# Expert tiles of two sizes (31 of 256 rows, 9 of 128) in place of 39 of 256, and two steps of the first attention in another order

## The chip, the cores and the metric

The kernel runs on one core of a Trainium2 chip. The metric is the device time of one execution in microseconds (us); kernels are compared by the median of several runs.

## What is computed

One decoder layer in fp32 with the norm behind each part, for 16 sequences of 256 tokens with 256 features: banded attention, cross attention over the sequence's own keys and 77 of a context, and a mixture of 8 experts, of which each token uses two.

```python
x = _layernorm(x + _L0_attn_ref(x, L0_attn_Wqkv, L0_attn_Wproj, L0_attn_bproj), axis=-1)
x = _layernorm(x + _L0_xattn_ref(x, ctx_2048, L0_xattn_w_qkv, L0_xattn_w_proj, L0_xattn_b_proj), axis=-1)
x = _layernorm(x + _L0_ffn_ref(x, L0_ffn_router_w, L0_ffn_router_b, L0_ffn_gate_w, L0_ffn_up_w, L0_ffn_down_w), axis=-1)
# in _L0_ffn_ref: topv, topi = top_k(x @ router_w.T + router_b, 2); gates = softmax(topv); then for each expert e
w = jnp.sum(gates * (topi == e), axis=-1)
h = jax.nn.silu(jnp.einsum('bth,fh->btf', x, gw)) * jnp.einsum('bth,fh->btf', x, uw)      # F = 1024
y = jnp.einsum('btf,hf->bth', h, dw)
acc = acc + y * w[..., None]
```

## The kernel before

It has three blocks, one behind the other, each with its own instruction list per engine. The order on each engine is written out by hand; semaphores tie the engines together.

**First attention** (`first_attention`, tiles named `b_`) goes over 16 batches, one sequence each. TensorE's order within a batch is in its `step`: eight pairs of heads' scores, mixed with the maxima of the next batch, the projection of the one before, and so on. The pieces that matter here are `turn_x` (four transposes of the normed x of the batch before, which wait for ScalarE's `b_xn`), `weigh_unit(st, 1)` (16 matmuls of probabilities by values, `b_pv`), `own_values` (12 matmuls into `b_a`, values of the next batch) and `project_q` (12 matmuls into `b_m`, which wait for `low_x`). VectorE's order is a list `due` of pairs (number of maxima before it, piece): `low_x` subtracts the high part of the turned x (`b_xnT`), `turn_out`, `invert`, `divide` and `turn_back` finish a unit of heads.

**Second attention** (tiles `c_`) also routes: it computes each token's two experts, counts them, and scatters the rows of x (with token, expert and gate) to one region per expert in `scratch_xs` in HBM. Behind the last batch, VectorE's `plan` turns the counts into two small tables: for each tile the expert (`expert_of`) and the first row in `scratch_xs` (`row_of`). SyncE and ScalarE store rows of zeros behind each region's end.

**Experts** (tiles `e_`) works off 39 tiles of 256 rows (TM = 256 in TMT = 2 blocks of P = 128), since 8192 rows in 8 regions, each rounded up to 256, never need more. Each fp32 operand is split in a high part and a rest (`hi`, `lo`), both fp32r, and each product is made of three matmuls (hi hi, hi lo, lo hi). For tile s:

- SyncE (`load`) loads gate and up weights (`gu_raw`, 1 MB each, two buffers), the rows (`e_xs`) and the down weights (`wd_raw`, 1 MB, one buffer). The gate and up loads of tile s stand behind the down load of tile s - 1, and the down load of tile s waits until GpSimd has split tile s - 1's.
- TensorE (`tile`) computes in four quarters (g = 0 to 3, two of the eight blocks of F each) gate and up into `e_g` and `e_u`. The weights are the stationary operand and x, turned, 256 columns, the moving one, so the result lies with F on the partitions, as the down product needs it. Then it turns the next tile's x (`turn`, L1922, four transposes) and computes y from h (stationary) and the down weights (moving): for each quarter it waits for `h_split`.
- ScalarE takes silu of gate, rounds the next tile's weights to `gu_hi` (a quarter at a time), h to `e_h_hi`, x to `e_x_hi`, and drains y by the gate's scale (L2003).
- VectorE multiplies up by silu (`e_h`, L2040), subtracts for `gu_lo` (L2020), `e_h_lo` (L2045) and `e_x_lo` (L2025).
- GpSimd (`step`) splits the next tile's down weights (`split`, eight operations, L2103 and L2104), computes the gates (`gates`) and adds the y of the tile to the sum in HBM by two indirect DMAs (`add`, L2090).

The helper `steps` unrolls two tiles in front and one at the end and loops over pairs.

## Time and profile before

| | |
|---|---|
| three runs | 1591.52, 1595.22, 1608.21 us |
| median | 1595.22 us |
| the profiled execution | 1594.1 us, its span 1592.3 us |
| mean granted TensorE clock | 0.955 |
| instructions | 40297 |

The span runs from the first to the last instruction of the profiled execution; the time around it is 1.8 us. Times in the rows below are from the start of that span. PE is TensorE's matmuls, PEld its weight loads, DVE VectorE, ACT ScalarE, POOL GpSimd, SP SyncE; a q behind an engine's name means that it issues or waits there.

### The profile page before, as it was taken

How to read it: one execution, taken by the hardware profiler on the slowest of the kernel's cores; microseconds unless marked ns; L12 is line 12 of the kernel's file. 1: busy time of each engine (PE TensorE's matmuls, PEld its weight loads, DVE VectorE, ACT ScalarE, POOL GpSimd, SP SyncE). 2: the span in 40 equal slices, each digit the busy share in tenths (PEclk: the TensorE clock that was granted, in tenths of full speed). 3: DMA queues.
4: the chain of work that ended last, by engine and by line, in shares of the span. 5: the costliest groups of instructions: out<-in, count | busy, mean ns of one | idle time of the engine just before them, and what ended most of it. 6: DMA issues, size and time to landing. Idle time of an engine off the chain costs nothing. (4 is left out here: it accounts for less than half of the span.)

```text
span 1592.3 us, 40297 instructions
## 1 busy us (share of the span) xinstructions
PE 1430.4 (90%) x12956; PEld 1221.2 (77%) x12956; DVE 1103.0 (69%) x2472; ACT 823.8 (52%) x1584; POOL 938.1 (59%) x1203
## 2 busy tenths in 40 slices
PE   4788989899879999999993899999999999999991
PEld 3677878787655555555552899999999999999991
DVE  3567676666668888888873666776776776677663
ACT  1344444444426566656661555555555555555554
POOL 5244444344211243233244699899899899989984
PEclk7899999999979999999996899999999999999996
DMA  8246564655734644444423575675676666566546
GB/s 195 78 121 155 130 157 122 157 136 135 167 101 137 201 142 142 136 135 148 135 67 107 201 229 188 229 229 187 222 230 195 209 229 208 188 239 219 185 128 222
DMA packets 198457, 268.31 MB, mean 169 GB/s; under 512 B 37664, under 2 KB 166128, under 8 KB 183408
## 3 DMA queue, kind: packets, MB, share of 16 engines
q1 hardware_dynamic: 181213, 246.76, 50.0%
q0 software_dynamic: 14304, 18.75, 5.6%
q10 hardware_dynamic: 2867, 1.88, 0.6%
q8 instruction: 39, 0.64, 0.2%
q14 instruction: 34, 0.28, 0.1%
HBM read 188.70 MB, written 52.65 MB: 152 GB/s over the span
## 5 line engine op out<-in xcount | busy, mean ns | idle before, releaser
L2020 DVE TENSOR_TENSOR gu_lo<-gu_raw,gu_hi 128x1024 fp32r<-128x1024 f32 x156 | 208.1, 1335 | 54.3 <-ACT gu_hi L1972 54.3
L2104 POOL TENSOR_TENSOR e_wd<-wd_raw,e_wd 128x512 fp32r<-128x512 f32 x156 | 235.9, 1512 | 12.7
L1525 DVE TENSOR_REDUCE nm<-c_sm 128x1 f32<-128x333 f32 x468 | 219.4, 485 | 23.5 <-PE c_sm L1266 22.3
L1972 ACT CAST gu_hi<-gu_raw 128x1024 fp32r<-128x1024 f32 x156 | 163.9, 1052 | 123.0 <-PE e_u L1941 102.7
L2040 DVE TENSOR_TENSOR e_h<-e_u,e_silu 128x512 f32<-128x512 f32 x156 | 107.1, 687 | 162.5 <-PE e_u L1941 160.5
L1454 ACT ACTIVATE c_pm<-c_st 128x512 f32<-128x512 f32 x256 | 138.8, 594 | 107.3 <-PE c_st L1279 106.8
L2090 POOL DMA_INDIRECT scratch_sum<-e_y,e_home x78 | 166.4, 2133 | 44.0 <-issue 31.2
L1957 PE MATMUL e_y<-e_wd,e_h_hi 128*128 128x256 f32 x624 | 180.0, 288 | 0.0
L1959 PE MATMUL e_y<-e_wd,e_h_lo 128*128 128x256 f32 x624 | 176.2, 282 | 0.0
L1939 PE MATMUL e_g<-e_x_hi,gu_hi 128*128 128x256 f32 x624 | 174.5, 280 | 1.4 <-DVE e_x_lo L2025 1.4
L1958 PE MATMUL e_y<-e_wd,e_h_hi 128*128 128x256 f32 x624 | 175.5, 281 | 0.0
L1940 PE MATMUL e_g<-e_x_lo,gu_hi 128*128 128x256 f32 x624 | 174.4, 280 | 0.0
L1941 PE MATMUL e_g<-e_x_hi,gu_lo 128*128 128x256 f32 x624 | 174.3, 279 | 0.0
L1941 PE MATMUL e_u<-e_x_hi,gu_lo 128*128 128x256 f32 x624 | 174.2, 279 | 0.0
L1940 PE MATMUL e_u<-e_x_lo,gu_hi 128*128 128x256 f32 x624 | 174.1, 279 | 0.0
L1939 PE MATMUL e_u<-e_x_hi,gu_hi 128*128 128x256 f32 x624 | 174.1, 279 | 0.0
L1266 PE MATMUL c_sm<-ks,qs 96*128 96x333 bf16 x468 | 144.3, 314 | 19.5 <-DVE nm L1525 18.1
L2045 DVE TENSOR_TENSOR e_h_lo<-e_h,e_h_hi 128x512 fp32r<-128x512 f32 x156 | 148.4, 951 | 2.7 <-ACT e_h_hi L1995 2.7
L831 DVE TENSOR_REDUCE b_nm<-b_sm 128x2 f32<-128x272 f32 x256 | 108.7, 431 | 57.3 <-PE b_sm L459 54.9
L2103 POOL CAST e_wd<-wd_raw 128x512 fp32r<-128x512 f32 x156 | 136.4, 875 | 5.1 <-DMA wd_raw<-in_wd 4.9
L705 ACT ACTIVATE b_pm<-b_st 128x272 f32<-128x272 f32 x256 | 93.8, 396 | 76.6 <-PE b_st L476 74.4
L1939 PEld LDWEIGHTS e_g<-e_x_hi,gu_hi 128*128 128x128 f32 x624 | 119.0, 191 | 1.8 <-DVE e_x_lo L2025 1.8
(235 smaller groups left out, 4044.8 us busy)
## 6 DMA issues: line engine op xcount, KB each, us to landing
gu_raw<-in_wg SPq DMA_DIRECT2D x39, 1024.0 KB, 7.0
gu_raw<-in_wu SPq DMA_DIRECT2D x39, 1024.0 KB, 9.9
wd_raw<-in_wd SPq DMA_DIRECT2D x39, 1024.0 KB
qs<-b_own SPq DMA_DIRECT2D x192, 64.0 KB, 2.7
ks<-b_own SPq DMA_DIRECT2D x180, 64.0 KB, 2.8
e_xs<-scratch_xs SPq DMA_DIRECT2D x39, 260.0 KB, 9.6
ks<-scratch_k SPq DMA_DIRECT2D x64, 124.9 KB, 2.4
scratch_q<-planes SPq DMA_DIRECT2D x16, 384.0 KB, 3.0
```

Source lines behind the costliest of these rows:

```text
L1525: nc.vector.reduce_max(nm[:, st.par, n // TT, n % TT:n % TT + 1], sm_bank[n % sms][:, 0:NK], AX.X, negate=True).then_inc(sm_drained, 1)
L1939: nc.tensor.matmul(out, hi, x_hi[:, k], start=(k == 0), stop=False)
L1940: nc.tensor.matmul(out, hi, x_lo[:, k], start=False, stop=False)
L1941: last = nc.tensor.matmul(out, lo, x_hi[:, k], start=False, stop=(k == KT - 1))
L1957: nc.tensor.matmul(out, hi, wd[:, st.par, m, 0], start=(m == 0), stop=False)
L1958: nc.tensor.matmul(out, hi, wd[:, st.par, m, 1], start=False, stop=False)
L1959: last = nc.tensor.matmul(out, lo, wd[:, st.par, m, 0], start=False, stop=(m == FM - 1))
L1972: nc.scalar.copy(gu_hi[:, :, :, cut], gu_raw[:, st.par, :, :, cut]).then_inc(gu_high, 1)
L2020: nc.vector.tensor_tensor(gu_lo[:, :, :, cut], gu_raw[:, st.par, :, :, cut], gu_hi[:, :, :, cut], ALU.subtract).then_inc(gu_split, 1)
L2045: nc.vector.tensor_tensor(h_lo[:, g * MM:(g + 1) * MM], h[:, g % 2], h_hi[:, g * MM:(g + 1) * MM], ALU.subtract).then_inc(h_split, 1)
L2090: pool.indirect_dma_start(out=hbm["sum"], out_offset=bass.IndirectOffsetOnAxis(ap=home[:, st.par, t:t + 1], axis=0), in_=y[:, st.par, t], ...
L2104: nc.gpsimd.tensor_tensor(wd[:, st.par, cut, 1], wd_raw[:, cut], wd[:, st.par, cut, 0], ALU.subtract).then_inc(wd_split, 1)
```

## The change

The expert stage has 31 full tiles of 256 rows and 9 small ones of 128. Which tile is small is fixed by a list; the tables of `plan` say which rows go there. The first region's first 128 rows are tile 0. The loop's body is now ten tiles, run three times.

```diff
-NTILE = (2 * B * N + NE * (TM - 1)) // TM
+FULL, SMALL = TM // P, 1
+FRONT = (SMALL, FULL, FULL, SMALL, FULL)
+TURN = (FULL, FULL, FULL, SMALL, FULL, FULL, FULL, FULL, SMALL, FULL)
+TURNS = 3
+BACK = (FULL, FULL, SMALL, FULL, FULL)
+FORMS = FRONT + TURN * TURNS + BACK
+NTILE = len(FORMS)
```

In a small tile TensorE uses x as the stationary operand and the weights as the moving one, 256 columns. So gate and up come out with the rows on the partitions, and h is turned by TensorE, two blocks for each quarter, into a bank of PSUM of its own or into the second y bank; ScalarE and VectorE split it from there, a quarter later than in a full tile.

```diff
+            def turn_h(st, g):
+                if g >= 2:
+                    pe.wait_ge(h_split, st.s * MP + (g - 1))
+                elif g == 1:
+                    pe.wait_ge(y_ready, st.blocks)
+                pe.wait_ge(h_ready, st.s * MP + (g + 1))
+                for m in range(MM):
+                    last = nc.tensor.transpose(h_bank[g % 2][:, m * P:(m + 1) * P], h[:, g % 2, 0, m * P:(m + 1) * P],
+                                               const[:, IDENT:IDENT + P])
+                last.then_inc(h_turned, 1)
+
+            def small_tile(st):
+                pe.wait_ge(x_split, st.s + 1)
+                for g in range(MP):
+                    if st.since(1) or g >= 2:
+                        pe.wait_ge(h_ready, st.s * MP + (g - 1))
+                    pe.wait_ge(gu_split, st.s * MP + (g + 1))
+                    for i, bank in enumerate((g_bank, u_bank)):
+                        out = bank[g % 2][:, 0:MM * P]
+                        for k in range(KT):
+                            hi, lo = (a[:, i, k, g * MM * P:(g + 1) * MM * P] for a in (gu_hi, gu_lo))
+                            nc.tensor.matmul(out, x_hi[:, k, 0:P], hi, start=(k == 0), stop=False)
+                            nc.tensor.matmul(out, x_hi[:, k, 0:P], lo, start=False, stop=False)
+                            last = nc.tensor.matmul(out, x_lo[:, k, 0:P], hi, start=False, stop=(k == KT - 1))
+                        last.then_inc(gu_filled, 1)
+                    if g >= 1:
+                        turn_h(st, g - 1)
+                turn(st.following())
+                turn_h(st, MP - 1)
+                pe.wait_ge(wd_split, st.s * WDQ + WDQ)
+                # one block of y: for each quarter a wait for h_split, then 2 x 3 matmuls of 256 columns
```

On VectorE a small tile's operations over h have 256 elements, and `e_h_lo` of a quarter stands behind the next quarter's `e_h` (ScalarE's order is changed in the same way); the weights' split keeps its size.

```diff
+            def h_part(st, g):
+                dve.wait_ge(h_high, st.s * MP + (g + 1))
+                cut = slice(g * MM, (g + 1) * MM)
+                if st.parts == SMALL:
+                    nc.vector.tensor_tensor(h_lo[:, cut, 0:P], h_bank[g % 2][:, 0:MM * P].rearrange("p (m t) -> p m t", m=MM),
+                                            h_hi[:, cut, 0:P], ALU.subtract).then_inc(h_split, 1)
...
+                    if lag and g >= 1:
+                        h_part(st, g - 1)
                     if st.before(NTILE - 1):
-                        gu_part(following(st), g)
-                    dve.wait_ge(h_high, st.s * MP + (g + 1))
...
+                        gu_part(st.following(), g)
+                    if not lag:
+                        h_part(st, g)
```

SyncE's and GpSimd's order is kept. A small tile loads one block of rows, has one gate operation and one indirect DMA; its weights are loaded and split as a full tile's. The down weights' raw buffer is one, as before:

```diff
-                for t in range(TMT):
-                    pool.wait_ge(y_ready, st.s * TMT + (t + 1))
+                for t in range(st.parts):
+                    pool.wait_ge(y_ready, st.blocks + (t + 1))
```

`plan` works over 16 segments (8 regions in full tiles, and what is left of each in small ones) in place of 8. It has these lines more, and `c_past` and its companions grow from 39 x 8 to 40 x 16 elements:

```diff
+                chain.link(nc.vector.tensor_tensor(filled[:, NE:SEGS], filled[:, NE:SEGS], filled[:, 0:NE], ALU.subtract))
+                chain.link(nc.vector.tensor_scalar(beyond[:], ends[:, NE - 1:NE], -float(NFULL), 0.0, ALU.add, ALU.max))
+                chain.link(nc.vector.tensor_tensor(item[:], beyond[:].to_broadcast([P, NTILE]),
+                                                   const[:, SPLIT:SPLIT + NTILE], ALU.min))
+                chain.link(nc.vector.tensor_tensor(item[:], const[:, PLACE:PLACE + NTILE], item[:], ALU.subtract))
```

In the first attention one piece moves on TensorE and one on VectorE:

```diff
-                tail(turn_x, st)
                 weigh_unit(st, 1)
+                tail(turn_x, st)
                 ahead(own_values, st, 1)
...
-                       (16, tail, low_x, st), (16, turn_out, st, 1), (16, invert, st, 1), (16, divide, st, 1),
+                       (16, turn_out, st, 1), (16, invert, st, 1), (16, tail, low_x, st), (16, divide, st, 1),
```

TensorE in the first attention, where the scores of heads 8 to 11 are done; `b_m1` is where x is turned to, `b_pv` unit 1's product, `b_a` the next batch's values. Before:

```order
L459 MATMUL b_sm1<-ks,qs 128x136 x2
L556 MATMUL b_m1<-consts,b_xn 128x128 x4
L492 MATMUL b_pv<-b_pm,va 32x136 x8
L405 MATMUL b_a<-gu_hi 128x256
L405 MATMUL b_a<-gu_lo,gu_hi 128x256
```

and now:

```order
L516 MATMUL b_sm1<-ks,qs 128x136 x2
L549 MATMUL b_pv<-b_pm,va 32x136 x8
L613 MATMUL b_m1<-consts,b_xn 128x128 x4
L462 MATMUL b_a<-gu_hi 128x256
L462 MATMUL b_a<-gu_lo,gu_hi 128x256
```

The transposes, which wait for `b_xn`, have changed places with the product of unit 1.

VectorE in the expert stage, the first tile, behind the three parts of `gu_lo` that belong to it. Before:

```order
L2040 TENSOR_TENSOR e_h<-e_u0,e_silu 128x512
L2020 TENSOR_TENSOR gu_lo<-gu_raw,gu_hi 128x4x256
L2045 TENSOR_TENSOR e_h_lo<-e_h,e_h_hi 128x512
L2040 TENSOR_TENSOR e_h<-e_u1,e_silu 128x512
L2020 TENSOR_TENSOR gu_lo<-gu_raw,gu_hi 128x4x256
```

and now, in the small tile that has its place:

```order
L2198 TENSOR_TENSOR e_h<-e_u0,e_silu 128x256
L2167 TENSOR_TENSOR gu_lo<-gu_raw,gu_hi 128x4x256
L2198 TENSOR_TENSOR e_h<-e_u1,e_silu 128x256
L2185 TENSOR_TENSOR e_h_lo<-e_turned,e_h_hi 128x2x128
L2167 TENSOR_TENSOR gu_lo<-gu_raw,gu_hi 128x4x256
L2198 TENSOR_TENSOR e_h<-e_u0,e_silu 128x256
L2185 TENSOR_TENSOR e_h_lo<-e_y1,e_h_hi 128x2x128
```

`e_h_lo` has moved behind the next quarter's `e_h` and reads PSUM (`e_turned`, `e_y1`) in place of `e_h`; `gu_lo` is what it was.

TensorE at the end of that small tile's last gate and up quarter:

```order
L2039 MATMUL e_u1<-gu_hi,e_x_lo 128x256
L2023 MATMUL e_turned<-consts,e_h 128x128 x2
L2009 MATMUL e_t<-consts,e_xs 128x128 x4
L2023 MATMUL e_y1<-consts,e_h 128x128 x2
L2053 MATMUL e_y0<-e_wd,e_h_hi 128x256
```

Before, the transposes into `e_t` stood alone between the last up matmul and the first down matmul; now the turning of h's third and fourth quarters stands on both sides of them.

## Rows read from the trace of the kernel before

**Rows 1.** The page, section 1: busy us, share of the span, instructions.

```profile
PE 1430.4 (90%) x12956; PEld 1221.2 (77%) x12956; DVE 1103.0 (69%) x2472; ACT 823.8 (52%) x1584; POOL 938.1 (59%) x1203
```

**Rows 2.** Windows: length, busy us of PE, PEld, DVE, ACT, POOL; PEclk, DMA, GB/s.

```profile
1120.00:1160.00 40.00, 40.00 (x344) 40.00 (x343) 29.10 (x31) 21.97 (x35) 36.65 (x34) 1.00 0.68 225
```

**Rows 3.** The chain that ended last (start, us, what), then TensorE's timeline at 1300.

```profile
897.79 0.44 PE e_t L1922 x4
...
1536.77 0.44 PE e_t L1922 x4
...
1300.40 0.28 PE L1939 MATMUL e_g<-e_x_hi,gu_hi 128*128 128x256 f32 x1
```

**Rows 4.** VectorE's timeline, one expert tile.

```profile
1303.61 0.69 DVE L2040 TENSOR_TENSOR e_h<-e_u,e_silu 128x512 f32<-128x512 f32 x1 [4.20 <-PE e_u L1941]
1304.60 1.23 DVE L2020 TENSOR_TENSOR gu_lo<-gu_raw,gu_hi 128x1024 fp32r<-128x1024 f32 x1 [0.30 <-ACT gu_hi L1972]
1305.75 0.68 DVE L2045 TENSOR_TENSOR e_h_lo<-e_h,e_h_hi 128x512 fp32r<-128x512 f32 x1
...
1313.00 1.55 DVE L2020 TENSOR_TENSOR gu_lo<-gu_raw,gu_hi 128x1024 fp32r<-128x1024 f32 x1 [0.24 <-ACT gu_hi L1972]
1314.48 1.77 DVE L2045 TENSOR_TENSOR e_h_lo<-e_h,e_h_hi 128x512 fp32r<-128x512 f32 x1
...
L2040 DVE TENSOR_TENSOR e_h<-e_u,e_silu 128x512 f32<-128x512 f32 x156 | 107.1, 687 | 162.5 <-PE e_u L1941 160.5
```

**Rows 5.** GpSimd's timeline, starts of four splits, and the page's row of the scatters.

```profile
916.40 1.49 POOL L2103 CAST e_wd<-wd_raw 128x512 fp32r<-128x512 f32 x1
...
932.77 1.21 POOL L2103 CAST e_wd<-wd_raw 128x512 fp32r<-128x512 f32 x1
...
1294.82 1.20 POOL L2103 CAST e_wd<-wd_raw 128x512 fp32r<-128x512 f32 x1
...
1312.26 1.20 POOL L2103 CAST e_wd<-wd_raw 128x512 fp32r<-128x512 f32 x1
...
L2090 POOL DMA_INDIRECT scratch_sum<-e_y,e_home x78 | 166.4, 2133 | 44.0 <-issue 31.2
```

**Rows 6.** SyncE's timeline, and the page's row of the up loads (last: us to landing).

```profile
1304.53 0.33 SPq L1904 DMA_DIRECT2D wd_raw<-in_wd  x1
...
gu_raw<-in_wu SPq DMA_DIRECT2D x39, 1024.0 KB, 9.9
```

**Rows 7.** ScalarE's timeline, the same expert tile.

```profile
1300.24 0.84 ACT L2003 ACTIVATE e_y<-e_y,e_gate 128x256 f32<-128x256 f32 x2 [3.82 <-PE e_y L1959]
...
1303.52 1.05 ACT L1972 CAST gu_hi<-gu_raw 128x1024 fp32r<-128x1024 f32 x1 [0.82 <-PE e_u L1941]
```

**Rows 8.** First attention, timeline of TensorE and VectorE in one batch.

```profile
288.10 0.66 PE L556 MATMUL b_m<-consts,b_xn 128*128 128x128 f32 x4 [0.85 <-ACT b_xn L747]
288.68 0.70 PE L492 MATMUL b_pv<-b_pm,va 128*32 128x136 f32 x16
289.31 0.39 PE L405 MATMUL b_a<-gu_hi 128*128 128x256 f32 x1
289.41 0.69 DVE L912 TENSOR_TENSOR b_xnT<-b_m,b_xnT 128x512 fp32r<-128x512 f32 x1 [1.59 <-ACT b_xnT L719]
```

**Rows 9.** First attention, another batch: TensorE's transposes, and the window around them.

```profile
261.50 1.12 PE L556 MATMUL b_m<-consts,b_xn 128*128 128x128 f32 x4 [0.91 <-ACT b_xn L747]
...
250.00:275.00 25.00, 22.76 (x230) 19.02 (x229) 16.06 (x44) 10.65 (x27) 10.98 (x17) 0.93 0.56 139
```

**Rows 10.** The plan on VectorE, and the first row of the expert block.

```profile
862.98 0.48 DVE L1672 TENSOR_TENSOR c_past<-consts,c_ends 128x312 f32<-128x312 f32 x1
...
866.14 0.17 DVE L1684 CAST row_of<-c_rowf 1x39 int32<-1x39 f32 x1
...
878.56 0.38 SPq L1885 DMA_DIRECT2D e_xs<-scratch_xs  x1
```

**Rows 11.** VectorE's timeline, the first expert tile.

```profile
883.73 6.01 DVE L2020 TENSOR_TENSOR gu_lo<-gu_raw,gu_hi 128x1024 fp32r<-128x1024 f32 x3 [0.26 <-ACT gu_hi L1972]
```

More of the change, by code:

```diff
@@ L91, in steps, with __init__, following, through_last_but_one @@
         body(Step(s, s % lanes, s // lanes, s, s))
+class Tile(Step):
+    def __init__(self, s, at, low, high, half, parts, blocks, smalls):
+        super().__init__(s, at % 2, half, low, high)
+        self.at, self.parts, self.blocks, self.smalls = at, parts, blocks, smalls
+    def following(self):
+        return Tile(self.s + 1, self.at + 1, self.low + 1, self.high + 1, self.half + self.par, FORMS[self.at + 1],
+                    self.blocks + self.parts, self.smalls + (self.parts == SMALL))
+    def through_last_but_one(self):
+        return self.blocks - FORMS[self.at - 1]
+def tiles(eng, body, chain=None, per_turn=0):
+    F, T = len(FRONT), len(TURN)
+    def one(at, i=None):
+        blocks, smalls = sum(FORMS[:at]), FORMS[:at].count(SMALL)
+        if i is None:
+            body(Tile(at, at, at, at, at // 2, FORMS[at], blocks, smalls))
+        else:
+            body(Tile(i * T + at, at, at, at + (TURNS - 1) * T, i * (T // 2) + at // 2, FORMS[at],
+                      i * sum(TURN) + blocks, i * TURN.count(SMALL) + smalls))
+    for at in range(F):
+        one(at)
+    start = chain.at if chain else 0
+    with eng.Fori(0, TURNS) as i:
+        if chain:
+            chain.at, chain.inside = i * per_turn + start, 0
+        for at in range(F, F + T):
+            one(at, i)
+        if chain:
+            assert chain.inside == per_turn, chain.inside
+    if chain:
+        chain.at, chain.inside = start + TURNS * per_turn, None
+    for at in range(F + T * TURNS, NTILE):
+        one(at)
 def alone(eng):
@@ L1129, in second_attention @@
         base = kept["count"]
[L1130 to L1136 removed]
+        over = sb("over", [P, SEGS, LEVELS])
+        filled = sb("filled", [P, SEGS])
+        below = sb("below", [P, SEGS, SEGS])
+        ends = sb("ends", [P, SEGS])
+        skip = sb("skip", [1, SEGS])
+        beyond = sb("beyond", [P, 1])
+        item = sb("item", [P, NTILE])
+        later = sb("later", [P, NTILE])
+        wrap = sb("wrap", [P, NTILE])
+        past = sb("past", [P, NTILE, SEGS])
+        past2 = sb("past2", [1, NTILE, SEGS])
         rowf = sb("rowf", [1, NTILE])
@@ L1847, in experts @@
         t_bank = bank("t")
+        h_bank = [bank("turned"), y_bank[1]]
         gu_loaded, wd_loaded = kept["gu_loaded"], kept["wd_loaded"]
@@ L1905, in load @@
                     "a p n -> p (a n)")).then_inc(wd_loaded, 16)
-            steps(sp, load, total=NTILE, front=2, back=1)
-            sp.wait_ge(added, NTILE * TMT * 16)
+            tiles(sp, load)
+            sp.wait_ge(added, sum(FORMS) * 16)
             for i in range(ROUNDS):
@@ L1961, in tile @@
                                     last.then_inc(y_filled, 1)
-            steps(pe, tile, total=NTILE, front=2, back=1)
+            tiles(pe, tile)
         @block.scalar
@@ L2105, in split @@
                                             ).then_inc(wd_split, 1)
-            gates(Step(0, 0, 0, 0, 0))
-            split(Step(0, 0, 0, 0, 0))
+            gates(first)
+            split(first)
             def step(st):
                 if st.before(NTILE - 1):
-                    split(following(st))
-                    gates(following(st))
+                    split(st.following())
+                    gates(st.following())
                 add(st)
-            steps(pool, step, chain=chain, per_pair=4 + 2 * WDQ, total=NTILE, front=2, back=1)
-            pool.wait_ge(added, NTILE * TMT * 16)
+            tiles(pool, step, chain=chain, per_turn=len(TURN) * (2 + WDQ))
+            pool.wait_ge(added, sum(FORMS) * 16)
             chain.link(nc.gpsimd.memset(power[:], -0.5))
```

179 lines of the change are left out of this document (117 added, 62 removed).

## Prediction

> **What bounds the kernel now.** I read the page first: TensorE is busy 90% of the span, and VectorE, the next of them, 69% [rows 1]. Then I read windows of 40 us over the expert stage, which takes the last 700 us: TensorE 40.00 of 40.00 us busy at the full granted clock, VectorE 29, ScalarE 22, GpSimd 36.6 [rows 2]. The chain that ended last gives the beat: the four transposes of x stand once in each tile, from 897.79 to 1536.77 us in 38 rows, so a tile takes 638.98 / 37 = 17.27 us [rows 3]. A tile is 144 matmuls of 256 columns and the transposes (0.44), so a matmul is issued every (17.27 - 0.44) / 144 = 0.117 us. 39 tiles at 17.27 are 673 of the 1592 us.
>
> TensorE is not alone. I take one tile, whose gate and up matmuls start at 1300.40 (call that T; [rows 3]), and read the others against it. VectorE does e_h, gu_lo, e_h_lo four times and e_x_lo once [rows 4]. It starts at T + 3.2, after a wait of 4.20, and its last e_h_lo ends at T + 15.9, when the last quarter of the down matmuls (T + 16.0) is due: it has nearly no slack. GpSimd runs without a wait for anyone: the split of the down weights starts at 1294.82, gates and two scatters follow, the next split starts at 1312.26, a cycle of 17.44 [rows 5]. SyncE waits for the end of the split and issues the next down load at 1304.53; so the split ends at T + 4.1 and is wanted at T + 11.8, 7.5 us in hand. Behind that load it issues gate and up of the tile after next; up goes out 1.9 later and lands 9.9 after its issue, at T + 16 [rows 6], and ScalarE wants it at T + 17.3 + 3.1: 4.4 in hand.
>
> **The change, part by part.** *Fewer rows.* 31 full tiles in place of 39: 8 x 17.27 = 138.2 us go.
>
> *Nine small tiles come.* TensorE's own work in one is 48 gate and up matmuls and 24 down matmuls of 256 columns, 8 transposes of h and the next x: 72 x 0.117 + 12 x 0.11 = 9.7 us. But VectorE still has the whole weights to subtract. Per small tile: gu_lo 4 x 1.25 = 5.0 [rows 4], e_h and e_h_lo 8 times with 256 elements, e_x_lo 0.68. No row has these two at 256; the bounds are half of e_h's 0.69 (0.35) and the whole 0.69. I take 0.43, near the lower end, since ScalarE drains 256 elements of PSUM in 0.84 / 2 [rows 7]. Sum 5.0 + 3.4 + 0.7 = 9.1 us, against 9.7 for TensorE, and now each waits for the other within a quarter.
>
> The walk, from a small tile's first matmul: a quarter's 12 matmuls end at 1.4; e_h starts 0.4 later (in the row's tile the quarter of 24 matmuls ends at T + 2.8 and e_h starts at T + 3.2), gu_hi runs 1.7 to 2.8 (1.05, [rows 7]), and gu_lo cannot start sooner. From there VectorE goes back to back in its new order (gu_lo, e_h, e_h_lo of the quarter before): gu_lo 0 ends 4.0, e_h 1 at 4.4, e_h_lo 0 at 4.9, gu_lo 1 at 6.1, e_h 2 at 6.5, e_h_lo 1 at 7.0, gu_lo 2 at 8.2, e_h 3 at 8.6. TensorE turns quarter 3 at 8.9 to 9.1 and only then may start the down matmuls: 24 x 0.117 = 2.8, to 11.9. VectorE meanwhile ends e_h_lo 3 at 10.7 and e_x_lo at 11.4, in time. So 11.9 us, with TensorE idle 2.2 of them.
>
> Three things come on top. (a) GpSimd lengthens VectorE: e_h_lo takes 0.68, but 1.77 where the new split starts, and gu_lo 1.55 in place of 1.23 [rows 4]. In the small tile only gu_lo 0 meets the end of a split: 0.3 to 0.8, I take 0.5. (b) The tile behind. The next split starts one full cycle after the last, at the small tile's T + 11.7, ends near 21.5, and is wanted at 12.4 + 11.8 = 24.2, so TensorE does not wait; the cycle after it has one scatter less (2.13, [rows 5]) and one gate operation less, some 14.9, and brings GpSimd back. The up weights for two tiles on land at 16 and are wanted at 12.4 + 3.1 = 15.5; half a us late, and VectorE makes up about 0.8 a tile. But half of that split now runs beside VectorE's busy quarters. I take 0.5, bounds 0 and 3 (two quarters at the worst lengthenings, 2 x (0.8 + 1.1), less 0.8). (c) TensorE's clock. Right after a wait of 0.91 us the four transposes took 1.12 in place of 0.66 us [rows 8, 9]: the half clock, and the window of 25 us around it has a granted clock of 0.93, which is 1.75 us of matmuls lost at most [rows 9]. The small tile has a wait of 1.3 to 1.5 us. Not all waits do it: 4 of the 16 batches of the first attention have such slow transposes. A quarter of nine at up to 1.75 us is 0.4 a tile, bounds 0 and 1.75. Together 13.3 us; nine are 119.7.
>
> Expert stage: -138.2 + 119.7 = **-18.5 us**. At 11.9 a tile it would be -31.1, at 16.1 it would be zero with the next part counted.
>
> A rule weighed. Over all 156 of them e_h, which reads PSUM, takes 0.687 us in the mean, as in the row of the tile, while e_h_lo with both inputs in SBUF goes from 0.68 to 1.77 [rows 4]. The Trainium skill, "GPSIMD Engine Reference", section Key points, has GpSimd contend with VectorE operations that read two SBUF inputs. By that rule the small tile's e_h_lo, which now reads the turned bank in PSUM, can't be lengthened, as in the sum; without it two of the four could be, by 1.1 each, or 20 us over nine tiles.
>
> *First attention.* TensorE waits 0.85 us for xn, turns x (0.66), then weighs unit 1 (0.63 to its successor's start) [rows 8]. Put ahead, the weighing fits into the wait: own_values starts at 288.7 in place of 289.31. VectorE's turn_out and invert move into its own wait of 1.59 in front of low_x, so low_x ends at 290.1 as before; project_q can start at 290.4 with the handoff, and starts at 290.85 now. So 0.45 us a batch in 14 batches, 6.3 us (own_values' 12 matmuls end at 289.31 + 1.5 now), provided that the rest of a batch keeps TensorE's pace (VectorE's waits behind it end on TensorE or ScalarE behind it). With less idle time some of the three half-clock stretches of the loop may go too, 0.5 (the transposes' own loss) to 1.75 each. Bounds: 0 (each batch is caught by a later wait) and 6.3 + 5.2 = 11.5. I take **-7 us**.
>
> *The plan.* The chain of small VectorE operations behind the last batch ends at 866.3 now. It gets ten more, and four go from 312 to 640 elements, each 0.48 now [rows 10]: 10 x 0.2 + 4 x (0.48 to 0.5, by elements) + 0.5 for the three that double = 4.5 us, to 870.8. Its cover is what the next block waits for, the stores of zeros and the last scatters: its first row stands at 878.56, 12 us behind the chain's end, so nothing is added; without that cover it would be 4.5. *The first tile* is small: its x lands a little sooner, then it is bound by gu_lo (three in 6.01 us beside GpSimd's first split, [rows 11]) as before; it saves about what the others save. *The last tile* is full as before. The 8 transposes of h and the wait for the y bank inside turn_h are in the walk; y was drained at T + 0.9 and is asked for at 4.5.
>
> Sum: 1594.1 - 18.5 - 7 = 1568.6 us for the profiled run. The median of the runs before lies 1.1 above it (1595.2), so **1570 us**. One per cent, 16 us, is about what a measurement here can tell from no change.
>
> **The rivals.** *TensorE and VectorE alone set the small tile* (11.9 to 12.4), and the attention gives all it can: 1594.1 - 138.2 + 9 x 12.1 - 9.5 = 1555 us. For it: the walk. Against: GpSimd has no gap anywhere in the stage.
>
> *GpSimd becomes the bound.* Its cycle is 17.44 in the rows, 17.27 in the mean as it keeps step, and 14.9 for a small tile; four and one are 84.0 to 84.7, against 4 x 17.27 + 13.3 = 82.4 for TensorE. Then each group of five costs 1.6 to 2.3 more, and eight groups 13 to 18 us: 1583 to 1588. Against it: from the split at 916.40 to the one at 932.77, where it was behind, a cycle took 16.37 [rows 5], so it can catch up, 0.9 a tile.
>
> *Half clock in every small tile*: 1.75 in place of 0.4, 12 us more: 1582.
>
> *Slower than before.* GpSimd's split and VectorE's subtractions fall on top of one another for good, once the fixed phase between them (the split lies in VectorE's wait of 4.2 us) is broken. The price is in the first tile: 2.0 us a gu_lo in place of 1.23 [rows 11]. Then a small tile takes 11.9 + 4 x 0.8 = 15.1 and the tile behind it another 3: 18.1, and nine are 163; 1594.1 - 138.2 + 163 - 7 = 1612. It decides from 16.1 us a small tile. Against it: three full tiles follow each small one, and the rows show GpSimd returning into phase within one or two tiles.
>
> **How the numbers follow.** Forecast 0.48 (1560 to 1576), the better case 0.17, GpSimd or clock 0.27 (1576 to 1589, where they come in part or in full), slower 0.08. The range takes in the better case's far end and the third: 1551 to 1588. Faster by over 1% means below 1579: 0.48 + 0.17 + a fifth of 0.27 = 0.70; slower by over 1% (above 1611) 0.07; the rest, 0.23, within.
>
> **What would show it.** Transposes of x 17.1 to 17.5 us apart in full tiles and 12 to 14.5 at positions 0, 3, 8, ... 37; VectorE without gaps in small tiles, the last turning of h at T + 9; e_h_lo there 0.4 us, never above 0.6; GpSimd's waits on wd_raw near nothing; first attention with no wait before turn_x above 0.3. Wrong if small tiles take over 15 us, if full tiles behind them grow by more than 2, or if TensorE still waits 0.8 us ahead of turn_x.

## The result, and the profile after

The changed kernel takes 1579.75 us (median of 11 runs, 1575.95 to 1582.73); the kernel before, on the same chip, 1603.12 (11 runs, 1584.7 to 1610.05). The ratio is 0.9865, with a 95% interval of 0.9839 to 0.9891: 17 to 26 us less. The profiled execution has a span of 1578.5 us. Two rows of its page: the busy line (section 1), and the engines' shares of the chain that ended last (section 4).

```profile
PE 1387.7 (88%) x12510; PEld 1172.5 (74%) x12510; DVE 1094.3 (69%) x2497; ACT 815.7 (52%) x1590; POOL 938.5 (59%) x1200
...
POOL 28%; issue 7%; DMA 6%; PE 2%; ACT 1%; POOLq 1%; DVE 0%; SPq 0%; ACTq 0%; DVEq 0%
```

And a window over the expert stage (its length, busy us of PE, PEld, DVE, ACT, POOL; PEclk, DMA, GB/s):

```profile
870.00:1545.00 675.00, 635.86 (x5308) 627.59 (x5308) 452.86 (x518) 367.49 (x587) 601.28 (x575) 0.98 0.63 209
```

TensorE lost 42.7 us of work [rows 1], yet the span is 13.8 us shorter. In [rows 2] it had no idle time; now it idles 39 of 675 us in the expert stage, and the chain that ended last runs through GpSimd (28%), no longer through TensorE's tiles (43% of the span before, the pieces of [rows 3]). By the first and last matmul of each stage:

| | before | after | forecast |
|---|---|---|---|
| first attention, us | 468.0 | 453.3 | -7 |
| second attention | 385.9 | 386.2 | 0 |
| from there to the first expert matmul | 22.8 | 21.8 | 0 |
| expert stage | 676.5 | 678.0 | -18.5 |

So in this pair of executions the whole difference is in the attention, and the expert stage gave nothing. The pair's spans differ by 13.8 us, and the medians by 17 to 26: the profiled execution of the kernel before was one of its faster ones (1594.1 us, against its median of 1603.12). The stage's tiles, from first matmul to first matmul: the small ones 16.8 (tile 0), 13.2, 14.7, 13.3, 13.8, 11.7, 11.8, 11.7 and 13.3 us; the full ones 18.0 in the mean of 31, against 17.27 before. Most are 16.9 to 17.6; the long ones stand behind small ones (1: 19.5, 4: 19.1, 9: 18.0, 14: 23.3, 24: 19.4, 34: 19.4, 38: 19.1; 14 and 24 hold a gap of 4.25 and 2.33 us at their end, told below, so that without it they took 19.0 and 17.0) and at 15 (21.0) and 25 (19.2).

**A small tile and the tile behind it.** Tile 8 is small and starts at 1004.69, tile 9 at 1019.38. VectorE's timeline of both:

```profile
1007.80 1.85 DVE L2167 TENSOR_TENSOR gu_lo<-gu_raw,gu_hi 128x1024 fp32r<-128x1024 f32 x1 [0.98 <-ACT gu_hi L2104]
1009.57 0.41 DVE L2198 TENSOR_TENSOR e_h<-e_u,e_silu 128x256 f32<-128x256 f32 x1
1009.91 0.41 DVE L2185 TENSOR_TENSOR e_h_lo<-e_turned,e_h_hi 128x256 fp32r<-128x256 f32 x1
1010.24 2.34 DVE L2167 TENSOR_TENSOR gu_lo<-gu_raw,gu_hi 128x1024 fp32r<-128x1024 f32 x1
...
1013.17 1.21 DVE L2167 TENSOR_TENSOR gu_lo<-gu_raw,gu_hi 128x1024 fp32r<-128x1024 f32 x1
...
1025.57 1.41 DVE L2167 TENSOR_TENSOR gu_lo<-gu_raw,gu_hi 128x1024 fp32r<-128x1024 f32 x1 [2.46 <-ACT gu_hi L2104]
```

It goes back to back through the small tile, as the walk had it, and `e_h_lo` from the PSUM bank takes 0.41. But two of its `gu_lo` are lengthened (1.85 and 2.34, the last two 1.21), since GpSimd's split of the down weights lasts to T + 6.8 here (T is again the tile's first matmul). The last turning of h starts at 1014.86, T + 10.2, and not at T + 9. In the tile behind, `gu_lo` waits for `gu_hi`. Why, the timelines of GpSimd (the last operation of the split), SyncE and ScalarE show:

```profile
1010.20 1.30 POOL L2267 TENSOR_TENSOR e_wd<-wd_raw,e_wd 128x512 fp32r<-128x512 f32 x1
...
1011.53 0.33 SPq L1991 DMA_DIRECT2D wd_raw<-in_wd  x1
1012.76 0.33 SPq L1981 DMA_DIRECT2D gu_raw<-in_wg  x1
1013.19 0.38 SPq L1981 DMA_DIRECT2D gu_raw<-in_wu  x1
...
1024.47 1.06 ACT L2104 CAST gu_hi<-gu_raw 128x1024 fp32r<-128x1024 f32 x1 [2.84 <-DMA gu_raw<-in_wu]
```

The split ends, the next down load goes out (1011.53), and only behind it, on the same queue, the up load of the tile after next (1013.19). It is there 11.3 us later, 2.84 us late for ScalarE. Two groups of the waits over the stage (us in total, times, longest):

```profile
ACT gu_hi L2104 <- DMA gu_raw<-in_wu: 22.2, 9, 3.9
...
PE e_y L2023 <- DVE e_h L2198: 13.3, 13, 2.1
```

**Where GpSimd stands.** The split is no slower here than before (8.4 to 9.6 us for tiles 3 to 15, 9.7 before). For tile 8, as for most of them, it starts later, 2.6 to 2.8 us ahead of the tile's first matmul in place of 5.6. The start of tile 8's split in the changed kernel (T = 1004.69), and of one split in e1, whose expert stage is that of the kernel before (T = 1219.13, tile 20):

```profile
1002.14 1.19 POOL L2266 CAST e_wd<-wd_raw 128x512 fp32r<-128x512 f32 x1
...
1216.37 1.20 POOL L2103 CAST e_wd<-wd_raw 128x512 fp32r<-128x512 f32 x1
```

So the small tiles do not make this phase. With 39 full tiles the stage ran in it in all five other profiles that leave the casts on GpSimd (e1, e4 up to its first way back, e10, e11, e12), at 17.1 and 17.5 us a tile; the earlier phase of [rows 5], with the split's end at T + 4.1, stands only in the one profile that the prediction read. What the small tiles add is that GpSimd cannot hold its place. From the split at 948.89 its cycles are 19.00, 17.11, 17.14, 15.40 and 15.08 us, 83.7 for four full tiles and a small one, without a gap of note. In the long one the gate operations take 4.6 us, beside VectorE's busy quarters, in place of 2.8.

**Tiles 15 and 25.** Tile 15's first gate matmul starts 4.25 us behind the last down matmul of tile 14, after a wait for nothing that the profile shows. The same stands ahead of tile 25 with 2.33 us. Both are where the loop of ten tiles goes back to its top. The DMA queues of the trace show what is loaded there. From 955 to 1545 us the two queues that it calls "instruction" moved nothing in the kernel before; in the changed kernel they moved (packets, MB, share):

```profile
q8 instruction: 42, 0.69, 0.5%
q14 instruction: 33, 0.27, 0.1%
```

Three of these packets fall between 1121.0 and 1124.9 us, in the gap itself. The two matmuls around it:

```profile
1120.72 0.28 PE L2091 MATMUL e_y<-e_wd,e_h_lo 128*128 128x256 f32 x1
1124.97 0.58 PE L2071 MATMUL e_g<-e_x_hi,gu_hi 128*128 128x256 f32 x1 [3.97 <-issue]
```

From within this gap on the granted clock is at the half (1.2 GHz) for 6.8 us. GpSimd, whose own stop of this kind was shorter there (2.46 us), is behind it ahead of its old place: its split of the next tile's weights, which used to start 14.3 us behind a tile's first matmul (2.8 ahead of the next one's), starts 4.8 to 8.8 behind it, in VectorE's busy quarters, and most of its eight operations take 1.6 us in place of pairs of 0.6 and 1.3. But for tiles 24 and 25 that state lasts until tile 28, with full tiles of 17.5 to 17.9.

**First attention.** The wait ahead of the turning of x was 0.85 us [rows 8]; it is 0.22 now:

```profile
281.63 0.66 PE L613 MATMUL b_m<-consts,b_xn 128*128 128x128 f32 x4 [0.22 <-ACT b_xn L804]
```

The usual batch (median of the 15 distances between the starts of that turning) takes 24.60 us in place of 25.27, and the three batches of 26.6 us in the loop, each with a half-clock stretch like that of [rows 9], are gone.

### The profile page after: what moved, and what is told of

It reads as the page before. It is cut to its first block and busy times, and to the rows that moved or that the text cites. A ratio compares the mean times of both kernels' runs of the same rounds, so it can differ in the third digit from the quotient of the medians.

```text
span 1578.5 us, 38927 instructions
## 1 busy us (share of the span) xinstructions
PE 1387.7 (88%) x12510; PEld 1172.5 (74%) x12510; DVE 1094.3 (69%) x2497; ACT 815.7 (52%) x1590; POOL 938.5 (59%) x1200
## 5 line engine op out<-in xcount | busy, mean ns | idle before, releaser
L2198 DVE TENSOR_TENSOR e_h<-e_u,e_silu 128x512 f32<-128x512 f32 (+1 forms) x160 | 99.6, 623 | 177.4 <-PE e_u L2073 148.8
L2071 PE MATMUL e_g<-e_x_hi,gu_hi 128*128 128x256 f32 x496 | 139.9, 282 | 15.2 <-DVE e_h L2198 9.2
L2089 PE MATMUL e_y<-e_wd,e_h_hi 128*128 128x256 f32 x496 | 143.8, 290 | 2.9 <-DVE e_h_lo L2188 2.9
L2091 PE MATMUL e_y<-e_wd,e_h_lo 128*128 128x256 f32 x496 | 140.1, 283 | 0.0
L2090 PE MATMUL e_y<-e_wd,e_h_hi 128*128 128x256 f32 x496 | 139.6, 281 | 0.0
L2073 PE MATMUL e_u<-e_x_hi,gu_lo 128*128 128x256 f32 x496 | 139.0, 280 | 0.0
L2072 PE MATMUL e_u<-e_x_lo,gu_hi 128*128 128x256 f32 x496 | 138.9, 280 | 0.0
L2071 PE MATMUL e_u<-e_x_hi,gu_hi 128*128 128x256 f32 x496 | 138.9, 280 | 0.0
L2072 PE MATMUL e_g<-e_x_lo,gu_hi 128*128 128x256 f32 x496 | 138.8, 280 | 0.0
L2073 PE MATMUL e_g<-e_x_hi,gu_lo 128*128 128x256 f32 x496 | 138.6, 279 | 0.0
L2188 DVE TENSOR_TENSOR e_h_lo<-e_h,e_h_hi 128x512 fp32r<-128x512 f32 x124 | 113.3, 914 | 2.8 <-ACT e_h_hi L2122 2.8
```

The costliest lines, as they stand in the source:

```text
L2071: nc.tensor.matmul(out, hi, x_hi[:, k], start=(k == 0), stop=False)
L2072: nc.tensor.matmul(out, hi, x_lo[:, k], start=False, stop=False)
L2073: last = nc.tensor.matmul(out, lo, x_hi[:, k], start=False, stop=(k == KT - 1))
L2089: nc.tensor.matmul(out, hi, wd[:, st.par, m, 0], start=(m == 0), stop=False)
L2091: last = nc.tensor.matmul(out, lo, wd[:, st.par, m, 0], start=False, stop=(m == FM - 1))
```

## The experiments

All medians and ratios are against runs of the kernel before on the same chip; "stage" is the expert stage of the profiled execution, 676.5 us before and 678.0 in the changed kernel. Six profiles with 39 tiles in loops of two or none gave 676.0 to 681.8, so 3 us of stage are no finding. e5 to e8 have four runs each, e3 seven, the others 10 or 12; e10 to e12 have one.

| kernel | median, us | ratio (95%) | stage, us |
|---|---|---|---|
| e1 before, attention moves | 1590.7 | 0.9942 (0.9909 to 0.9976) | 679.9 |
| e2 gate and up loads first | 1605.1 | 1.0023 (0.9995 to 1.0051) | 704.2 |
| e3 changed, no loop | 1585.8 | 0.9905 (0.9871 to 0.9939) | 670.7 |
| e4 before, ten tiles in the body | 1616.2 | 1.0097 (1.0070 to 1.0124) | 695.6 |
| e5 changed, again | 1586.3 | 0.9884 (0.9847 to 0.9921) | 674.2 |
| e6 changed, casts on ScalarE | 1548.6 | 0.9648 (0.9611 to 0.9684) | 639.2 |
| e7 the same, no loop | 1544.6 | 0.9623 (0.9586 to 0.9661) | 636.0 |
| e8 before, both | 1587.7 | 0.9884 (0.9840 to 0.9929) | 676.0 |
| e9 changed, two raw buffers | 1598.0 | 0.9959 (0.9925 to 0.9993) | 693.5 |

### e1: the attention's moves alone

```diff
+                weigh_unit(st, 1)
                 tail(turn_x, st)
-                weigh_unit(st, 1)
...
-                       (16, tail, low_x, st), (16, turn_out, st, 1), (16, invert, st, 1), (16, divide, st, 1),
+                       (16, turn_out, st, 1), (16, invert, st, 1), (16, tail, low_x, st), (16, divide, st, 1),
```

> The kernel before (39 tiles of 256 rows) with the two moves in the first attention alone. Theory A: the whole difference of the first attention between the two profiles, 14.7 us, comes from the two moves: 14 to 15 us less than before (ratio 0.991). Theory B: the moves are worth the 7 us of the prediction, and the rest was a different number of half-clock stretches in the two profiled executions: 7 us less (ratio 0.9955), first attention 461 to 466 us long.

The first attention took 453.5 us and its usual batch 24.60, as in the changed kernel: theory A by the profile. By the ratio it is 9.3 us, with 4 to 15 inside the interval. The size moves a little from one execution to the next, and the last batches show more or less half clock in each: the stage took 465.5 to 468.3 us in three profiles with the old order and 452.0 to 459.1 in nine with the new one, means 467.3 and 456.3. So the moves are worth 11 us, between the two theories, and about half of the changed kernel's gain.

### e10 and e11: one move each

> The kernel before with TensorE's move alone (weigh_unit 1 ahead of turn_x). The usual batch of the first attention takes 25.27 us before and 24.60 with both moves. Theory A: TensorE's move fills the wait for xn and gives nearly all of it: 24.6 to 24.8. Theory B: low_x on VectorE stands late behind it and both are needed: 25.0 or more.

> The kernel before with VectorE's move alone (turn_out and invert of unit 1 ahead of low_x). Theory A: VectorE waited there anyway for the turned x, so the move alone changes nothing or makes low_x a little later: 25.2 to 25.5 us a batch. Theory B: it releases a later wait of TensorE: 24.9 or less.

One execution each. TensorE's move alone: 25.06 us a batch, 463.2 us for the first attention; VectorE's alone: 25.34 and 468.1. Before is 25.27, both are 24.60. Theory B holds for e10, by little, and A for e11: with TensorE's move alone its wait ahead of the turning shrinks just as much (to 0.22 us), but the batch gains 0.21 of 0.67 us. That `low_x`, still ahead of the work on unit 1, holds the rest back fits this, but is not shown. TensorE's move pays in full only with VectorE's, which alone gives nothing.

### e2: gate and up loads ahead of the wait for the split

```diff
+                if st.before(NTILE - 1):
+                    gate_up(st.following())
+                e = sp.value_load(expert_of[0:1, bass.ds(st.s, 1)], min_val=0, max_val=NE - 1)
                 if st.since(1):
                     sp.wait_ge(wd_split, st.s * WDQ)
```

`gate_up` is the gate and up part of `load`, taken out of it with its wait for `gu_split`.

> The changed kernel, but SyncE issues the gate and up loads of tile s + 1 ahead of its wait for the split of tile s - 1 (they stood behind the down load of tile s, which waits for that split). Theory A, late up weights: full tiles behind a small one are 19.1 to 19.5 us long because their first gu_hi waits for the up weights; with these early, they go back to 17.1 to 17.3, which is 6 x 2.1 = 12 us and whatever of the later full tiles recovers: 1563 to 1569 on the profile's scale, ScalarE's waits for gu_raw near nothing. Theory B, GpSimd's cycle is the bound (four of 17.1 and one of 14.9 are 83.3 us a group of five, against 81.7 for TensorE): at most 4 us less than the changed kernel, and the wait moves to the end of the split (first down matmul of a tile).

The up weights were in time, and the kernel got 26 us slower in the stage. Theory B's mechanism is seen (the wait at the end of the split), but not its size: it had at most 4 us less, and not a slower kernel. TensorE now waits for the split. Tile 6 is 21.9 us long; GpSimd's timeline of it, and TensorE's first down matmul:

```profile
972.47 1.20 POOL L2272 CAST e_wd<-wd_raw 128x512 fp32r<-128x512 f32 x1
973.75 1.30 POOL L2273 TENSOR_TENSOR e_wd<-wd_raw,e_wd 128x512 fp32r<-128x512 f32 x1
975.00 1.60 POOL L2272 CAST e_wd<-wd_raw 128x512 fp32r<-128x512 f32 x1
...
983.20 1.59 POOL L2273 TENSOR_TENSOR e_wd<-wd_raw,e_wd 128x512 fp32r<-128x512 f32 x1
...
985.03 0.36 PE L2095 MATMUL e_y<-e_wd,e_h_hi 128*128 128x256 f32 x1 [3.04 <-POOL e_wd L2273]
```

The split takes 12.3 us (972.47 to 984.79), beside a busy VectorE, where in the changed kernel's usual tile it takes 9.3. The late up weights were a symptom of the late split, and with the symptom taken away GpSimd settled in a worse phase. Why the earlier loads moved it there was not tried.

### e9: a second buffer for the raw down weights

```diff
-        gu_raw, wd_raw = kept["gu_raw"], kept["wd_raw"]
+        gu_raw = kept["gu_raw"]
+        wd_raw = [kept["wd_raw"], sb("wd_raw_b", [P, FM, C])]
...
-                if st.since(1):
-                    sp.wait_ge(wd_split, st.s * WDQ)
+                if st.since(2):
+                    sp.wait_ge(wd_split, st.s * WDQ - WDQ)
```

> The changed kernel with a second buffer for the raw down weights, so that SyncE no longer waits for the end of the split before it (neither the down load nor the gate and up loads queued behind it). Theory A, GpSimd's own time (split in full, 17.1 us a cycle and more beside a busy VectorE) is the bound: within 6 us of the changed kernel (1577 to 1590 beside its 1586), waits move to the first down matmul of a tile. Theory B, the queue behind the split is the bound: up weights in time, tiles behind a small one 17.1, small tiles 11.2 to 12: 20 to 35 us less, as with the casts on ScalarE.

Theory B falls: with no load waiting for the split before it the stage is 15 us longer, not 20 to 35 shorter. A is nearer, though its 1577 to 1590 was too good (1598.0, in runs from 1586.5 to 1609.4): the waits are where it put them, at the first down matmul (14.5 us in 7, and 8.5 in 3 in small tiles).

```profile
PE e_y L2090 <- POOL e_wd L2268: 14.5, 7, 5.4
...
PE e_y L2054 <- POOL e_wd L2268: 8.5, 3, 3.9
```

### e5 and e6: the casts of the down weights on ScalarE

```diff
+            def down_part(st):
+                act.wait_ge(wd_loaded, st.s * 16 + 16)
+                for q in range(WDQ):
+                    cut = slice(q * DM, (q + 1) * DM)
+                    nc.scalar.copy(wd[:, st.par, cut, 0], wd_raw[:, cut]).then_inc(wd_high, 1)
...
                     x_part(st.following())
+                    down_part(st.following())
...
-                    chain.link(nc.gpsimd.tensor_copy(wd[:, st.par, cut, 0], wd_raw[:, cut]))
+                    pool.wait_ge(wd_high, st.s * WDQ + (q + 1))
```

> The changed kernel itself once more, as the one to compare the next three with on this chip. Theory A (what the first profile of it shows is what it does every time): expert stage 675 to 681 us, gaps ahead of tiles 15 and 25 of 2 to 4.5 us, tiles 4, 9, 14, 34 and 38 from 18 to 19.5 us. Theory B (the missteps are chance of one execution): the gaps or the long tiles are not there.

> The changed kernel, but ScalarE takes over the four casts in the split of the down weights (in its wait ahead of the draining of y), and GpSimd keeps the four subtractions. Theory A, GpSimd's chain (split, down load, gate and up load behind it) is what eats the gain: its cycle falls from 17.1 to some 14 us, the split ends before T + 4, the up weights are in time, tiles behind a small one are 17.1 to 17.5 us, and the expert stage falls from 678 to 655 to 662 us: 14 to 23 us less than the changed kernel. Theory B, VectorE is what lacks time behind a small tile: tiles behind stay at 19 and the time within 4 us of the changed kernel.

e5 repeats the first profile: gaps of 3.05 and 3.02 us ahead of tiles 15 and 25, tiles 4, 9, 14, 34 and 38 at 17.7, 19.5, 21.0, 21.0 and 19.0 (tile 14 with its gap; tile 4 a little shorter and 34 longer than theory A said, and the stage, 674.2, just under its 675 to 681). Tile 24 took 22.4 with its gap. So the kind of misstep repeats, and its place and size vary. e6 is 37.7 us faster than e5, more than theory A's 14 to 23, and theory B falls: the eight small tiles behind the first take 11.2 us each, and the tiles behind them 17.1, but for 14 and 24 (18.8, with the loop's gap of 1.81); tile 1 took 18.0. Groups of VectorE's work from 885 to 1510 us (busy us, mean ns; idle time before them), of the changed kernel:

```profile
L2167 DVE TENSOR_TENSOR gu_lo<-gu_raw,gu_hi 128x1024 fp32r<-128x1024 f32 x148 | 216.3, 1462 | 35.6 <-ACT gu_hi L2104 35.6
L2188 DVE TENSOR_TENSOR e_h_lo<-e_h,e_h_hi 128x512 fp32r<-128x512 f32 x116 | 105.8, 912 | 0.0
```

and of e6, with GpSimd's subtractions:

```profile
L2177 DVE TENSOR_TENSOR gu_lo<-gu_raw,gu_hi 128x1024 fp32r<-128x1024 f32 x155 | 190.5, 1229 | 42.0 <-ACT gu_hi L2105 41.8
L2198 DVE TENSOR_TENSOR e_h_lo<-e_h,e_h_hi 128x512 fp32r<-128x512 f32 x124 | 84.9, 684 | 2.8 <-ACT e_h_hi L2131 2.8
...
L2277 POOL TENSOR_TENSOR e_wd<-wd_raw,e_wd 128x512 fp32r<-128x512 f32 x156 | 201.6, 1321 | 190.0 <-ACT e_wd L2120 190.0
```

GpSimd now waits 190 us of the 625; VectorE's operations are back at their shortest; and the half clock, which took five stretches of the changed kernel's stage (20.4 us at 1.2 GHz), is not seen in e6's stage behind the first 6 us of it, where the stretch from before the stage ends. The gain is larger than the expectation, which had counted GpSimd's cycle alone; the rows show what a free GpSimd gives back beside it, to VectorE, to the clock and in smaller gaps, but the runs do not tell these shares apart. ScalarE's four casts cost 2.19 us where it would have waited for the last down matmuls:

```profile
1014.73 2.19 ACT L2120 CAST e_wd<-wd_raw 128x512 fp32r<-128x512 f32 x4
1016.86 0.47 ACT L2160 ACTIVATE e_y<-e_y,e_gate 128x256 f32<-128x256 f32 x1
```

### e8: the same two on the kernel before

> The kernel before, 39 tiles of 256 rows, with the two moves of the attention and the casts on ScalarE. Theory A: here TensorE is the bound in every tile and the casts bring only the 0.36 us by which every other tile is longer (17.49 against 17.13): 5 to 7 us beside the attention's, expert stage 669 to 672, so that the tiles of 128 rows are worth 10 to 15 us once GpSimd is relieved. Theory B: the casts are in ScalarE's way (draining of y, first silu) and the tiles grow to 17.5 or more.

The stage is 676.0, as in the first profile: theory A's 669 to 672 did not come, and tiles of 17.5 still alternate with 17.1. The casts do seem to remove one thing: e1, e10, e11 and e12, with GpSimd doing them, have a long tile of 19.1 to 21.9 us between tiles 35 and 37 (stages of 679.9 to 681.8), and e8 has none; but the first profile of the kernel before has none either. With e6 at 639.2, the small tiles are worth 37 us once GpSimd is relieved, more than A's 10 to 15. Without that they are worth some 4 (679.8 in the mean of the five profiles with 39 tiles and the casts on GpSimd, 676.1 in the two of the changed kernel), which is hardly more than the profiles scatter. (Here 0.9884 against e1's 0.9942 is within the intervals, and its attention took 458.1.)

### e3, e4, e7 and e12: the loop

```diff
-    with eng.Fori(0, TURNS) as i:
...
-        for at in range(F, F + T):
-            one(at, i)
...
+    for at in range(F, F + T * TURNS):
+        one(at)
```

That is e3, and e7 and e12 in their kernels; e4 puts the body of `steps` ten times into a loop of three turns, for the expert stage alone.

> The changed kernel with the expert stage written out tile by tile in place of a loop of three turns of ten tiles. Theory A, code loading where the loop goes back: TensorE's gaps of 4.25 and 2.33 us ahead of tiles 15 and 25 are gone, tile 15 is 17 us long in place of 21.0, and the full tiles from 16 to 28, 17.5 to 17.9 us long, keep 17.1 since GpSimd stays in phase: 8 to 14 us less than the changed kernel. Theory B: the gaps come from a late transfer or from the clock: tiles 14 and 24 keep their gaps, less than 2 us of difference.

> The kernel before with nothing changed but the loop of the expert stage: three turns of ten tiles in place of eighteen of two. Theory A, code loading at the way back of a long body: TensorE has a gap of 2 to 4.3 us ahead of tiles 12 and 22, 5 to 8 us more than before in all. Theory B: no gap, same time as before.

> The same, and the expert stage written out without a loop. Theory A: the two gaps of 4.25 and 2.33 us go as well and nothing is left to disturb the phase: 6 to 8 us less than with the casts alone, expert stage 648 to 655. Theory B (with GpSimd relieved the gaps are hidden or recovered): within 2 us of the casts alone.

> The kernel before with the expert stage written out without a loop. In the loop of two tiles every other tile takes 17.49 in place of 17.13 us from the eleventh on. Theory A, the 0.36 us are the way back of the loop: all tiles take 17.1, expert stage 671 to 672 in place of 676.5. Theory B, they are GpSimd's cycle beside VectorE (17.44 us in the rows): the alternation stays.

e4 is the clear one: the kernel before, tile for tile, with ten in a body, is 1% slower, and TensorE has gaps of 4.36 and 3.92 us ahead of tiles 12 and 22, where the loop goes back.

Its timeline, the first matmul of tile 12:

```profile
1094.90 0.38 PE L1959 MATMUL e_g<-e_x_hi,gu_hi 128*128 128x256 f32 x1 [4.07 <-issue]
```

The gaps are 8.3 us, the stage is 19 longer than in the first profile, 16 longer than in the mean of the five: tile 12 takes 19.1 and tiles 22 to 30 17.8 to 21.5, with GpSimd thrown out of phase (from tile 12 on its split of the next weights starts 4.1 to 9.4 us behind a tile's first matmul, 14.3 to 14.7 before). Its instruction queues are as busy as the changed kernel's, 83 and 64 packets in the whole execution, where the page of the kernel before has:

```profile
q8 instruction: 39, 0.64, 0.2%
q14 instruction: 34, 0.28, 0.1%
```

Loading alone costs nothing that shows: written out, the stage is loaded all along too (40 and 20 packets from 955 to 1545 us in e12), and no gap stands in it. So the reading that fits is that TensorE waits for code at a jump back to tiles that it no longer holds. The trace marks the wait only as "issue" and does not name the load, but the work of the engines is the same in e4 as before, and nothing but the loop differs. e3 is the opposite: no gap, tile 15 and the full ones behind it 17.1, as theory A had it, and yet the stage is only 3.5 to 7.3 us below the changed kernel's two profiles, and the ratios (0.9905 here, 0.9884 and 0.9865 there) show no gain, where A had 8 to 14. Seven of the nine tiles behind small ones take 19.0 to 21.1 there, also tiles 19 and 24, which took 17.5 and (without the gap) 17.0 in the changed kernel. So the gaps cost 6.6 us directly, but the phase behind them spared some of the later tiles; why, was not tried. In e7, where GpSimd isn't the bound, the two gaps of 1.81 go and the stage falls by 3.2. The median falls by 4.0, between its two theories; the intervals against the kernel before overlap, since that one scatters more, but the four runs of e7 (1542.5 to 1546.6) all lie below the four of e6 on the same chip (1547.2 to 1549.9). e12 (one execution, stage 680.5) keeps the alternation of 17.1 and 17.5, so a way back over two tiles costs nothing that this shows, and what makes the 0.36 us stays open: e8 excludes GpSimd's casts too.

## Why the prediction was right, and where it was wrong

The number was near (1570, 1579.75 measured, inside the range; 25 us less forecast, 21.6 measured by the ratio), but that was in part luck. The greater term, -18.5 us for the expert stage, hardly came: +1.5 in the first pair of profiles, some -4 by the means. The smaller one came larger, -11 in place of -7. By the means the profiles place 11 us in the attention, 4 in the stage and 1 between, 16 in all; what is missing to the 21.6 (interval 17 to 26) they don't place.

The changed stage was to take 658 us and took 678. Of the 20 us, the full tiles are 22.6 above 17.27 each, where terms (b) and (c) had allowed 8.1. The two gaps are 6.6 of the 22.6, the nine tiles directly behind small ones 10.4 (1.2 a tile), and tiles 15 to 17 and 25, behind the loop's way back, 6.8; the others lie 1.2 under. The eight small tiles behind the first are 4 above the 12.4 of the walk and term (a).

**First attention: right in kind, the term was too small.** -7 us was -11. The working gave 0.45 us a batch, by `project_q`'s earlier start, and 0.67 came: the wait ahead of the turning fell by 0.63, and with VectorE's move beside it the rest of the batch followed (e10). The bounds (0 to 11.5) held it, and so did "no wait above 0.3".

**Fewer full tiles and the walk: right.** The walk of a small tile gave 11.9 us; 11.2 is what it takes when nothing else is in the way (e6), 12.9 in the mean of the last eight here, where the terms (walk, a, c) gave 12.8. TensorE's waits for VectorE ahead of the turnings are there (13.3 us in 13 for one of the two banks). Term (a) counted one lengthened `gu_lo`, and in tile 8 two were. The rule that was weighed agrees: by the Trainium skill ("GPSIMD Engine Reference", section Key points) GpSimd contends with VectorE's operations that have two inputs in SBUF, so that one which reads PSUM should be spared, and the trace agrees: `e_h_lo` of the small tiles took 0.41 us in the mean of all 36, also beside GpSimd's split.

**The tile behind, term (b): the step that failed.** It was 0.5 us a tile, with bounds of 0 and 3. It rested on "the split ends at T + 4.1 and is wanted at T + 11.8, 7.5 us in hand" [rows 5, 6] (the difference is 7.7): the up weights would be half a us late, VectorE would make that up, and the cycle behind would bring GpSimd back. The split ends at T + 6.8 in four of the nine small tiles, not because it is slower but because it starts 3 us later, and the up weights, queued behind it, come late: 22.2 us of waits in nine tiles, 3.9 at the longest. Six of the nine tiles behind were 18.0 to 19.5 us long (14 without its gap). GpSimd was not brought back: its five cycles take 83.7 us where TensorE was to take 82.4. So the slack in hand was that of one execution's phase, taken for the kernel's. At 1.2 us a tile the term lies within its bounds, but these were worked out from lengthened subtractions, not from a late load.

**Clock, term (c): a quarter of nine small tiles at up to 1.75 was 3.6 us.** Five stretches at the half clock, 20.4 us in all, cost up to 10.2, less what of them fell into waits. In e6 they are gone together with the long waits, so no run tells the clock's part from the waits'.

**Not seen at all: the way back of a ten-tile loop.** 6.6 us of gaps, tiles 15 (21.0) and 25, and the phase up to tile 28. The diff showed it: a loop of two tiles became one of ten (8 x 148 + 2 x 84 = 1352 matmuls and transposes on TensorE in place of 296). The Trainium skill ("Runtime: NRT & Kernel Launch", section Instruction fetch mechanics) says that a taken branch whose target is not in the current window of two pages has to fetch the target page first, gives a page 256 instructions, and gives TensorE memory for 2048. An estimate by that 2048: 2704 instructions (a weight load and a matmul each) don't fit and 592 do, and e4, e12 and the instruction queues agree. By two pages, 512 instructions, the old body would not fit either, and there the trace disagrees: nothing was loaded and no gap stood at its way back.

**The rivals.** "GpSimd becomes the bound" is what came, in part: the first groups of five that no way back disturbs (tiles 3 to 7, 8 to 12) take 83.4 and 83.7 us against the 84.0 to 84.7 that it worked out and the 82.4 of the forecast (later ones, in the other phase or with a gap, 80.6 to 93.2). It was set back because GpSimd had once made a cycle in 16.37 us [rows 5]; in the changed kernel it doesn't recover before the next small tile. In e6, with GpSimd relieved, a group takes 79.4. "Half clock in every small tile" and "slower" did not come, though e2 and e9 show the latter's mechanism, split and subtractions on top of one another, at 1598 to 1605. The better case, 1555, came only with GpSimd relieved, and went past it (1548.6).

**The plan:** its chain grew by 4.2 us (it ends 9.6 behind the last matmul of the second attention, 5.4 before), 4.5 forecast, and its cover held, 21.8 us in place of 22.8.

**The signs.** The last turning of h, `e_h_lo` and the wait ahead of `turn_x` came nearly as given, and so did most small tiles (13.2 to 14.7 and 11.7 us; 12 to 14.5 forecast). Two signs of being wrong came too: tiles 1 and 34 grew by 2.2 and 2.1 us, more than the 2 allowed, and tile 0, which the working had set apart as the first, took 16.8, over the 15 allowed.

## What to carry to other kernels

An engine with little idle time that has no wait is a bound in waiting: when the leading engine's work shrinks in some tiles, its whole cycle, and what its queue holds back behind it, must be costed in the new phase and not by the slack of the old, and the old phase itself should be read in more than one profile. When a late load is the visible wait, ask first why its issue is late: two edits that loosened the loads (e2, e9) made things worse, one that took four casts from GpSimd into ScalarE's idle time gave 38 us. And a loop body that grows from two tiles to ten is a change of its own, to be tried apart; the version with the casts on ScalarE and no loop (e7, 1544.6 us, 0.9623 of before) beats both kernels, and e6 by 4 us.

## What the runs showed of the hardware

GpSimd and VectorE lengthen each other both ways. In the kernel before, `e_h_lo` took 0.68 us beside GpSimd's gate operations and scatters (114 of them) and 1.76 beside a cast and a subtraction of the split (38). GpSimd's cast took 0.61 us alone (77), 1.06 in the mean beside `e_h_lo` (37) and 1.21 beside `gu_lo` (37), its subtraction 1.29 alone and 2.16 beside both (36). With the casts gone from GpSimd and its subtractions left (e6), `e_h_lo` took 0.685 beside them (29), as without, while the subtraction went from 1.29 to 1.47. It is not quite free: in e6 two of `gu_lo` beside a subtraction took 1.58 and 1.63 in place of 1.23, and in e8 one `e_h_lo` of 38 took 1.78. So what hurt VectorE were mostly the stretches where a cast and a subtraction followed each other. The rule of the Trainium skill ("GPSIMD Engine Reference", section Key points: contention where VectorE has two inputs in SBUF) is true of these stretches and doesn't foresee how little the subtractions alone did to VectorE. Whether GpSimd's casts do so by themselves no run shows.

The cost of a long loop's way back varies: 1.81 to 4.36 us on TensorE for bodies of ten tiles, smallest where GpSimd was relieved (e6, twice 1.81); why it differs is open. A body of two tiles was not loaded again at any of its turns between 955 and 1545 us; a body of ten was loaded all along.
